# Mamba scan on one core: the last column of each state is kept by transfers of SyncE instead of copies of ScalarE

## The chip, the core and the metric

The kernel runs on one core of a Trainium2 chip. A core has five engines, each with its own instruction stream: TensorE (PE in the profile), VectorE (DVE), ScalarE (ACT), GpSimd (POOL) and SyncE (SP), which here only issues transfers. They order their work among themselves by semaphores. Transfers (DMAs) run on 16 DMA engines that the core's queues share. The metric is the device time of one execution in microseconds (us).

## What is computed

The reference is two layers over 2 x 1024 tokens of width 512: attention, a clustered dense layer, a Mamba block (selective scan), and a mixture of small experts, each with layer norms and a residual. The change touches the scan alone:

```python
def step(h, inp):
    x_t, dt_t, B_t, C_t = inp
    dA = jnp.exp(dt_t[..., None] * A)                           # 1024 channels x 16 states
    dBx = dt_t[..., None] * B_t[:, None, :] * x_t[..., None]
    h = dA * h + dBx
    y = jnp.einsum('bdn,bn->bd', h, C_t)
    return (h, y)
```

## The kernel before

The scan stage splits the 2 x 1024 tokens into four blocks k of 512 (BLK) and the 1024 channels into eight tiles m of 128 partitions. One tile of one block is a turn T = 8k + m; in it the 16 states n are scanned one after another. Blocks 0 and 1 are the first sequence, 2 and 3 the second. Blocks 0 and 2 start from zero, blocks 1 and 3 from what the block before left: so in blocks 0 and 2 (`keeps(k)`) the last column of each scanned state, 128 x 1 numbers, is kept in `state[:, m, n]`, 256 columns in all.

Every engine has its program written out by hand, in order. Of one state n in a turn:

- ScalarE forms exp(dt A) into one of three PSUM slots (line 1325); VectorE (line 1456, two states at once) or GpSimd (line 1370, for four of the 16) forms the product dt B x into `dbx`.
- VectorE scans (line 1482) into `hs[:, n % RING, :]`, a ring of RING = 4 places, and counts up the semaphore `h`.
- GpSimd multiplies the scanned state by C into `hc` (line 1382), and TensorE adds the 16 of them up in PSUM (line 1160).
- In blocks 0 and 2, ScalarE copies column 511 of the ring's place into `state` (`keep_state`, line 1281), right behind an exponential, three states late, and counts up `carry`.

A scan that overwrites a place of the ring waits for the `hc` product and, by `carried`, for the copy of the state that was there four scans ago. The first four scans of a turn wait for the copies of the turn before, the first of blocks 1 and 3 too.

Beside this, the turn holds the projections of the next block (TensorE), its convolution (VectorE, line 1423), and the step sizes of the next turn, which go from TensorE (line 1152) through ScalarE (1265 to 1269) to VectorE (1431). After the last state the sum is gated (line 1439).

SyncE's program is, in each turn: load two weight tiles of 256 KB for a later turn (`load`, lines 1037 and 1041, each behind a wait for an earlier projection), then store the y of the turn before, 256 KB (`store`, line 1063, behind the wait for its gate). In the last turn of a block it also does `broadcast`: B and C of the next block (`bcT`, 64 KB) go to DRAM (line 1073), and after that has landed they come back in eight parts, each of four rows copied to all 128 partitions, 1 MB each (line 1086), of which the even parts are B and the odd ones C; each part waits until its rows in `bcb` are no more read. All transfers of this stage are on SyncE's one queue.

Of the kernel before, what the change touches and what calls it, by code (L numbers as in the profile page):

```python
# [18 lines left out]
ds = bass.ds  # L19
# [7 lines left out]
BLK = 512  # L27
# [87 lines left out]
def from_on(count, n):  # L115

    return not isinstance(count, int) or count >= n
# [773 lines left out]
NS = 16  # L891
# [23 lines left out]
def col(t, m, n=None):  # L915

    if n is not None:
        return tile(t, m)[:, n:n + 1]
    return t[:, m:m + 1] if isinstance(m, int) else t[:, ds(m, 1)]
# [30 lines left out]
def scan_stage(nc, ctx, ps, keep, work, xnT, weights_in, w_in, bc, x2_out, y_out):  # L950
# [7 lines left out]
    r = semaphores(nc, ctx, "r", "a neg dt_ones")  # L958
    i1 = semaphores(nc, ctx, "n", "masked st1 ag1 ln1 rs1 up x2 st2 ag2 ln2 rs2 xn tr ev store")
    s = semaphores(nc, ctx, "m", "wx0 wx1 wz0 wz1 px padded head tap conv xc pz zs xw_sel xp sq mean lnx rsx "  # L960
                   "dt_in bc_sb bc_out dtm dt_sel skip_sel ab ex lg dts u u_ps skip da dbx dbp h carry hc ys gate tail y0 y1")
    bc_load = [ctx.enter_context(nc.semaphore(f"m_bc{i}")) for i in range(NBC)]
    wx, wz, y_store = (s.wx0, s.wx1), (s.wz0, s.wz1), (s.y0, s.y1)
    PY, PU, PDA, PXP, PX, PZ = 0, 1, 2, 5, 6, 7
    PDT = PMEAN = PX
    with ExitStack() as mem:
# [55 lines left out]
        def kind(k, m):  # L1022

            first, last = isinstance(m, int) and m == 0, isinstance(m, int) and m == MT - 1
            return k >= 0, k < NB - 1, (k >= 0 if first else k < NB - 1), first, last

        with nc.Block() as block:
            @block.sync
            def _(sp):
                def load(k, m, par):  # L1030

                    T = k * MT + m
                    _, px, pz, first, _ = kind(k, m)
                    if px:
                        if from_on(T + MT, 2):
                            sp.wait_ge(s.px, T + MT - 1)
                        sp.dma_start(wxr[:, par, :, :], weight_tile(m)).then_inc(wx[par], 16)
                    if pz:
                        if from_on(T + MT - 1, 2):
                            sp.wait_ge(s.pz, T + MT - 2)  # L1040
                        sp.dma_start(wzr[:, 1 - par, :, :], weight_tile(2 * MT - 1 if first else m + (MT - 1))).then_inc(wz[1 - par], 16)

                def weight_tile(i):
                    return w_in[i] if isinstance(i, int) else w_in[ds(i, 1), :, :, :].rearrange("a p c n -> (a p) c n")

                def turn(k, m, par):
                    scans, px, _, first, last = kind(k, m)
                    if last and px:
                        load(k + 1, 0, 0)
                    elif not last:  # L1050
                        load(k, m + 1, 1 - par)
                    if scans and from_on(k * MT + m, 1):
                        store(k, m, par)
                    if last and px:
                        broadcast(k + 1)

                def store(k, m, par):

                    first = isinstance(m, int) and m == 0
                    sp.wait_ge(s.gate, k * MT + m)  # L1060
                    kb, mb = (k - 1, MT - 1) if first else (k, m - 1)
                    dst = y_out[kb, :, mb, :] if isinstance(mb, int) else y_out[kb, :, ds(mb, 1), :].rearrange("p a n -> p (a n)")
                    sp.dma_start(dst, yo[:, 1 - par, :]).then_inc(y_store[1 - par], 16)

                def broadcast(j):

                    sp.wait_ge(s.bc_sb, j + 1)
                    if j == 0:
                        sp.wait_ge(i1.store, 16 * NB)
                    if j:  # L1070
                        for q in bc_load:
                            sp.wait_ge(q, 16 * j)
                    sp.dma_start(bc[:, :], bcT[RK:NX, :]).then_inc(s.bc_out, 16)
                    sp.wait_ge(s.bc_out, 16 * (j + 1))
                    for i in range(NBC):
                        n = (i // 2) * ROWS_AT_ONCE
                        row = (i % 2) * NS + n
                        if j:

                            before = j * MT - 1  # L1080
                            if i % 2:
                                sp.wait_ge(s.hc, before * NS + n + ROWS_AT_ONCE)
                            else:
                                sp.wait_ge(s.dbx, before * (NS - NPD) + drives(n + ROWS_AT_ONCE))
                                sp.wait_ge(s.dbp, before * NPD + pool_drives(n + ROWS_AT_ONCE))
                        sp.dma_start(bcb[:, row:row + ROWS_AT_ONCE, :], bc[row:row + ROWS_AT_ONCE, :].unsqueeze(0)
                                     .broadcast_to([P, ROWS_AT_ONCE, BLK])).then_inc(bc_load[i], 16)

                def x2_tile(i):
                    t = i - X2_LAG  # L1090
                    if 0 <= t and t % TB == TB - 1:
                        sp.wait_ge(i1.x2, t + 1)
                        sp.dma_start(x2_out[t // TB].rearrange("(t p) d -> p t d", p=P),
                                     x2[:, t + 1 - TB:t + 1, :]).then_inc(i1.store, 16)

                load(-1, 0, 0)
                start(x2_tile, turn)
                for k in range(NB):
                    turns(sp, k, turn)
                sp.wait_ge(i1.store, 16 * NB)  # L1100
                store(NB, 0, 0)
                for q in y_store:
                    sp.wait_ge(q, 16 * NB * MT // 2)
# [110 lines left out]
            def _(act):  # L1214
# [60 lines left out]
                        act.wait_ge(s.dbx, T * (NS - NPD))  # L1275
                    act.activation(u, u_sb[:], ACT.Copy).then_inc(s.u_ps, 1)  # L1276

                def keep_state(T, m, n):

                    act.wait_ge(s.h, T * NS + n + 1)  # L1280
                    act.activation(col(state, m, n), hs[:, n % RING, BLK - 1:BLK], ACT.Copy).then_inc(s.carry, 1)

                def turn(k, m, par):
                    T = k * MT + m
                    scans, px, pz, first, last = kind(k, m)
                    for n in range(NS):
# [33 lines left out]
                        if scans:  # L1320
                            if n == 0:
                                act.wait_ge(s.dts, T + 1)
                            if n >= DA_BACK[n] or from_on(T, 1):
                                act.wait_ge(s.h, T * NS + n + 1 - DA_BACK[n])
                            act.activation(ps[:, PDA + DA_SLOT[n], :], dts[:, par, :], ACT.Exp,  # L1325
                                           scale=col(na, m, n)).then_inc(s.da, 1)
                            if n < RING - 1:
                                if keeps((k - 1) if first else k) and from_on(T, 1):
                                    keep_state(T - 1, MT - 1 if first else m - 1, NS + n + 1 - RING)
                            elif keeps(k):  # L1330
                                keep_state(T, m, n + 1 - RING)

                def x2_tile(i):
                    if i < T2:
# [71 lines left out]
            def _(dve):  # L1406
# [52 lines left out]
                def turn(k, m, par):  # L1459
# [3 lines left out]
                    for n in range(NS):  # L1463
                        if scans:
                            if n == 0:
                                dve.wait_ge(s.u_ps, T + 1)
                                if k == 0 and first:
                                    dve.wait_ge(i1.ev, T2)
                                drive(k, m, par, 0)
                            if n % 2 and n + 1 < NS and n + 1 not in POOL_DRIVES:  # L1470
                                drive(k, m, par, n + 1)
                            dve.wait_ge(s.da, T * NS + n + 1)
                            if n in POOL_DRIVES:
                                dve.wait_ge(s.dbp, T * NPD + pool_drives(n + 1))
                            else:
                                dve.wait_ge(s.dbx, T * (NS - NPD) + drives(n + 1))
                            if n >= RING or from_on(T, 1):
                                dve.wait_ge(s.hc, T * NS + n + 1 - RING)
                            kept = carried(k, m, n)
                            if kept is not None:  # L1480
                                dve.wait_ge(s.carry, kept)
                            dve.tensor_tensor_scan(hs[:, n % RING, :], ps[:, PDA + DA_SLOT[n], :], dbx[:, n % RING, :],  # L1482
                                                   0.0 if zero_start else col(state, m, n), ALU.mult, ALU.add).then_inc(s.h, 1)
                        if px and n == 0:
# [68 lines left out]
def carried(k, m, n):  # L1553

    first = isinstance(m, int) and m == 0
    if not keeps((k - 1) if first and n < RING else k):
        return None
    return k // SPB * (SPB - 1) * MT * NS + (k % SPB * MT + m) * NS + n + 1 - RING


NE = 8
# [345 lines left out]
```

## Time and profile before

| | us |
|---|---|
| median of 3 runs | 2366.74 (2362.43 to 2368.13) |
| the profiled execution, its time | 2363.01 |
| its span in the trace | 2361.2 |
| VectorE busy | 1693.3 (72%) |
| TensorE busy | 1951.7 (83%; ends of its pipelined products are modelled) |
| ScalarE busy | 1170.0 (50%) |
| GpSimd busy | 986.5 (42%) |

The scan's turns run from about 1172 to 2122 us: block 0 from 1172, block 1 from 1409, block 2 from 1655, block 3 from 1894. The stages before (attention, dense layer) and behind (out projection, experts) are not touched.

How to read the rows below. A row of a table of windows gives a stretch (start and end in us), its length, then for PE, PEld, DVE, ACT and POOL the busy us with the count of instructions in brackets, then the granted TensorE clock (1.00 is full), the DMA engines' busy share and GB/s. A row of waits gives who waited (engine, tile, line) for whom, the total us, how often, and the longest. A row of the timeline gives start, duration, engine, line, operation, out<-in, how many were merged, and in square brackets the idle time before it and who ended it. A row of transfers gives out<-in, the queue, how many, the size of one and the median us from issue to landing. A group of the page gives busy us and mean ns of one, then the idle time of the engine just before them.

### The profile page before, as it was taken

How to read it: one execution, taken by the hardware profiler on the slowest of the kernel's cores; microseconds unless marked ns; L12 is line 12 of the kernel's file. 1: busy time of each engine (PE TensorE's matmuls, PEld its weight loads, DVE VectorE, ACT ScalarE, POOL GpSimd, SP SyncE). 2: the span in 40 equal slices, each digit the busy share in tenths (PEclk: the TensorE clock that was granted, in tenths of full speed). 3: DMA queues.
4: the chain of work that ended last, by engine and by line, in shares of the span. 5: the costliest groups of instructions: out<-in, count | busy, mean ns of one | idle time of the engine just before them, and what ended most of it. 6: DMA issues, size and time to landing. Idle time of an engine off the chain costs nothing. (4 is left out here: it accounts for less than half of the span.)

```text
span 2361.2 us, 29384 instructions
## 1 busy us (share of the span) xinstructions
PE 1951.7 (83%) x7500; PEld 823.3 (35%) x7500; DVE 1693.3 (72%) x2531; ACT 1170.0 (50%) x2435; POOL 986.5 (42%) x775
## 2 busy tenths in 40 slices
PE   5489898898988938957888889888888877767997
PEld 3234343343433314533333323333333322223553
DVE  5467575565665605766499989998999989983554
ACT  3055564545645542225677666665776654431111
POOL 1000000000000001112199989998999889981121
PEclk9699999999999978978899999999999988998999
DMA  4451442514415043202320031001300130004120
GB/s 148 67 86 35 71 84 41 86 35 72 86 25 86 7 112 101 64 32 72 150 79 27 27 125 64 27 27 67 131 27 27 41 125 9 9 13 179 72 76 27
DMA packets 75335, 155.67 MB, mean 66 GB/s; under 512 B 13167, under 2 KB 26223, under 8 KB 70464
## 3 DMA queue, kind: packets, MB, share of 16 engines
q1 hardware_dynamic: 75199, 154.07, 25.0%
q8 instruction: 60, 0.98, 0.2%
q14 instruction: 76, 0.61, 0.1%
HBM read 119.47 MB, written 34.08 MB: 65 GB/s over the span
## 5 line engine op out<-in xcount | busy, mean ns | idle before, releaser
L1382 POOL TENSOR_TENSOR hc<-hs,work 128x512 f32<-128x512 f32 x512 | 671.1, 1330 | 87.4 <-DVE hs L1482 79.3
L1160 PE MATMUL ps<-hc,identity 128*128 128x512 f32 x1024 | 553.9, 650 | 108.9 <-POOL hc L1382 99.5
L519 ACT ACTIVATE probs<-ps 128x512 f32<-128x512 f32 (+1 forms) x608 | 316.6, 577 | 320.0 <-PE ps L429 168.5
L1325 ACT ACTIVATE ps<-dts,na 128x512 f32<-128x512 f32 x512 | 346.9, 684 | 207.7 <-DVE hs L1482 205.9
L1160 PEld LDWEIGHTS ps<-hc,identity 128*128 128x128 f32 x1024 | 186.4, 200 | 458.3 <-POOL hc L1382 314.6
L1482 DVE TENSOR_TENSOR_SCAN hs<-ps,state,dbx 128x512 f32<-128x512 f32 x256 | 316.5, 1267 | 15.2 <-ACT ps L1325 11.4
L635 POOL TENSOR_TENSOR t_sin<-q_swap,cos_sin 128x512 f32<-128x512 f32 x32 | 41.6, 1301 | 682.8 <-DVE q_swap L556 682.8
L1482 DVE TENSOR_TENSOR_SCAN hs<-ps,dbx 128x512 f32<-128x512 f32 x256 | 304.3, 1208 | 14.9 <-ACT ps L1325 6.5
L393 PE MATMUL ps<-k,q 96*128 96x512 bf16 (+3 forms) x768 | 237.5, 349 | 81.9 <-DMA q<-split_parts 73.1
L593 DVE TENSOR_REDUCE mx<-ps 128x1 f32<-128x512 f32 (+3 forms) x432 | 271.1, 665 | 32.9 <-PE ps L393 17.3
L593 DVE TENSOR_REDUCE nm<-ps 128x1 f32<-128x384 f32 (+3 forms) x176 | 107.2, 640 | 241.2 <-PE ps L396 240.0
L1456 DVE TENSOR_TENSOR dbx<-ps,work 128x1024 f32<-128x1024 f32 x192 | 230.3, 1200 | 12.0 <-ACT ps L1276 12.0
L426 PE MATMUL ps<-q,k 99*128 99x512 bf16 (+3 forms) x768 | 217.1, 337 | 14.0 <-issue 4.8
L360 PE MATMUL ps<-xnT,w 128*128 128x512 f32 (+1 forms) x384 | 200.7, 615 | 10.0 <-DMA w<-in_w_qkv 5.5
L440 PE MATMUL ps<-probs,va 128*32 128x512 f32 (+3 forms) x1536 | 162.9, 507 | 5.2 <-ACT probs L519 4.7
L393 PEld LDWEIGHTS ps<-k,q 96*128 96x128 bf16 x768 | 78.3, 103 | 244.3 <-DVE mx L593 92.8
L1370 POOL TENSOR_TENSOR dbx<-u_sb,work 128x512 f32<-128x512 f32 x128 | 162.4, 1269 | 0.0
L818 POOL TENSOR_TENSOR work<-x_sb,up 128x512 f32<-128x512 f32 x16 | 20.2, 1263 | 271.1 <-DVE up L852 271.1
L1652 PE MATMUL ps<-t_wo,t_y 128*128 128x512 f32 x256 | 114.2, 600 | 21.7 <-DMA t_y<-y_d 21.7
L1138 PE MATMUL ps<-scan_in,wzr 128*128 128x512 f32 x256 | 131.3, 608 | 0.0
L1124 PE MATMUL ps<-scan_in,wxr 128*128 128x512 f32 x256 | 119.2, 609 | 2.7 <-ACT scan_in L1342 2.7
L426 PEld LDWEIGHTS ps<-q,k 99*128 99x128 bf16 x768 | 74.3, 100 | 116.8 <-ACT probs L519 55.3
(178 smaller groups left out, 2415.5 us busy)
## 6 DMA issues: line engine op xcount, KB each, us to landing
work<-bc_d SPq DMA_DIRECT2D x32, 1024.0 KB, 10.9
split_parts<-parts SPq DMA_DIRECT2D x32, 384.0 KB, 4.8
k<-split_parts SPq DMA_DIRECT2D x48, 256.0 KB, 8.7
q<-split_parts SPq DMA_DIRECT2D x48, 256.0 KB, 8.6
wxr<-in_w_in SPq DMA_DIRECT2D x32, 256.0 KB, 2.7
wzr<-in_w_in SPq DMA_DIRECT2D x32, 256.0 KB, 2.6
y_d<-yo SPq DMA_DIRECT2D x32, 256.0 KB, 2.1
t_y<-y_d SPq DMA_DIRECT2D x4, 2048.0 KB, 10.5
```

Source lines behind the costliest of these rows:

```text
L360: mm = pe.matmul(pr_ps, w3[:, par, w, k, :], xnT[:, k, tokens(base, tb)], start=(k == 0), stop=(k == KC - 1))
L393: mm = pe.matmul(bank[:, y * w:y * w + w], q6[0:QK, head, i * P:i * P + P], k6[0:QK, head, BLK * p:BLK * p + w], start=True, stop=not diag)
L426: mm = pe.matmul(slot[:, y * w:y * w + w], k6[:, head, j * P:j * P + P], q6[:, head, hi - w:hi], start=True, stop=not diag)
L440: mm = pe.matmul(o_ps[VW * h:VW * h + VW, lo:hi], va[:, j, VW * h:VW * h + VW], probs[:, j % 2, h, lo:hi], start=(j == 0), stop=(n in COPY ...
L519: act.activation(probs[:, j % 2, h:h + heads, hi - w:hi], st_ps[u % SLOTS][:, 0:heads * w].rearrange("p (x n) -> p x n", x=heads), ACT.Exp ...
L593: dve.tensor_reduce(out, bank[:, 0:heads * w].rearrange("p (x n) -> p x n", x=heads), AX.X, ALU.max, negate=True).then_inc(a.max_rd, 1)
L1160: pe.matmul(ps[:, PY, :], keep.ident[:], hc[:, n % HC_RING, :], start=False, stop=(n == NS - 1)).then_inc(s.ys, 1)
L1325: act.activation(ps[:, PDA + DA_SLOT[n], :], dts[:, par, :], ACT.Exp, scale=col(na, m, n)).then_inc(s.da, 1)
L1370: pool.tensor_tensor(dbx[:, n % RING, :], u_sb[:], bcb[:, n, :], ALU.mult).then_inc(s.dbp, 1)
L1382: pool.tensor_tensor(hc[:, n % HC_RING, :], hs[:, n % RING, :], bcb[:, NS + n, :], ALU.mult).then_inc(s.hc, 1)
L1456: dve.tensor_tensor(dbx[:, n % RING:n % RING + 2, :], u.unsqueeze(1).broadcast_to([P, 2, BLK]), bcb[:, n:n + 2, :], ALU.mult).then_inc(s.d ...
L1482: dve.tensor_tensor_scan(hs[:, n % RING, :], ps[:, PDA + DA_SLOT[n], :], dbx[:, n % RING, :], 0.0 if zero_start else col(state, m, n), ALU ...
```

## The change

SyncE keeps the columns: one transfer of 128 x 4 bytes from `hs` to `state` for each state of blocks 0 and 2, behind a wait for its scan. They are put between the transfers that SyncE had in the turn: states 0 to 3 ahead of the weight loads, 4 to 7 ahead of the store, 8 to 15 after it; in the last turn of a block 8 to 11 go ahead of the broadcast, 12 and 13 ahead of its part 6, and 14 and 15 ahead of part 7. There is one semaphore for each place of the ring in place of the one `carry`, and `carried` counts landings on it. ScalarE's copies are gone.

```diff
--- before.py
+++ after.py
@@ -958,8 +958,9 @@
     r = semaphores(nc, ctx, "r", "a neg dt_ones")
     i1 = semaphores(nc, ctx, "n", "masked st1 ag1 ln1 rs1 up x2 st2 ag2 ln2 rs2 xn tr ev store")
     s = semaphores(nc, ctx, "m", "wx0 wx1 wz0 wz1 px padded head tap conv xc pz zs xw_sel xp sq mean lnx rsx "
-                   "dt_in bc_sb bc_out dtm dt_sel skip_sel ab ex lg dts u u_ps skip da dbx dbp h carry hc ys gate tail y0 y1")
+                   "dt_in bc_sb bc_out dtm dt_sel skip_sel ab ex lg dts u u_ps skip da dbx dbp h carry0 carry1 carry2 carry3 hc ys gate tail y0 y1")
     bc_load = [ctx.enter_context(nc.semaphore(f"m_bc{i}")) for i in range(NBC)]
+    carry = (s.carry0, s.carry1, s.carry2, s.carry3)
     wx, wz, y_store = (s.wx0, s.wx1), (s.wz0, s.wz1), (s.y0, s.y1)
     PY, PU, PDA, PXP, PX, PZ = 0, 1, 2, 5, 6, 7
     PDT = PMEAN = PX
@@ -1045,14 +1046,28 @@
 
                 def turn(k, m, par):
                     scans, px, _, first, last = kind(k, m)
+
+                    def keep_states(lo, hi):
+                        if not keeps(k):
+                            return
+                        for n in range(lo, hi):
+                            sp.wait_ge(s.h, (k * MT + m) * NS + n + 1)
+                            dst = state[:, m, n:n + 1] if isinstance(m, int) else state[:, ds(m, 1), n:n + 1].rearrange("p a n -> p (a n)")
+                            sp.dma_start(dst, hs[:, n % RING, BLK - 1:BLK]).then_inc(carry[n % RING], 16)
+
+                    keep_states(0, 4)
                     if last and px:
                         load(k + 1, 0, 0)
                     elif not last:
                         load(k, m + 1, 1 - par)
+                    keep_states(4, 8)
                     if scans and from_on(k * MT + m, 1):
                         store(k, m, par)
                     if last and px:
-                        broadcast(k + 1)
+                        keep_states(8, 12)
+                        broadcast(k + 1, keep_states)
+                    else:
+                        keep_states(8, NS)
 
                 def store(k, m, par):
 
@@ -1062,7 +1077,7 @@
                     dst = y_out[kb, :, mb, :] if isinstance(mb, int) else y_out[kb, :, ds(mb, 1), :].rearrange("p a n -> p (a n)")
                     sp.dma_start(dst, yo[:, 1 - par, :]).then_inc(y_store[1 - par], 16)
 
-                def broadcast(j):
+                def broadcast(j, keep_states):
 
                     sp.wait_ge(s.bc_sb, j + 1)
                     if j == 0:
@@ -1074,6 +1089,8 @@
                     sp.wait_ge(s.bc_out, 16 * (j + 1))
                     for i in range(NBC):
                         n = (i // 2) * ROWS_AT_ONCE
+                        if i >= NBC - 2:
+                            keep_states(12 + 2 * (i - NBC + 2), 14 + 2 * (i - NBC + 2))
                         row = (i % 2) * NS + n
                         if j:
 
@@ -1274,11 +1291,6 @@
                     if from_on(T, 1):
                         act.wait_ge(s.dbx, T * (NS - NPD))
                     act.activation(u, u_sb[:], ACT.Copy).then_inc(s.u_ps, 1)
-
-                def keep_state(T, m, n):
-
-                    act.wait_ge(s.h, T * NS + n + 1)
-                    act.activation(col(state, m, n), hs[:, n % RING, BLK - 1:BLK], ACT.Copy).then_inc(s.carry, 1)
 
                 def turn(k, m, par):
                     T = k * MT + m
@@ -1324,11 +1336,6 @@
                                 act.wait_ge(s.h, T * NS + n + 1 - DA_BACK[n])
                             act.activation(ps[:, PDA + DA_SLOT[n], :], dts[:, par, :], ACT.Exp,
                                            scale=col(na, m, n)).then_inc(s.da, 1)
-                            if n < RING - 1:
-                                if keeps((k - 1) if first else k) and from_on(T, 1):
-                                    keep_state(T - 1, MT - 1 if first else m - 1, NS + n + 1 - RING)
-                            elif keeps(k):
-                                keep_state(T, m, n + 1 - RING)
 
                 def x2_tile(i):
                     if i < T2:
@@ -1478,7 +1485,7 @@
                                 dve.wait_ge(s.hc, T * NS + n + 1 - RING)
                             kept = carried(k, m, n)
                             if kept is not None:
-                                dve.wait_ge(s.carry, kept)
+                                dve.wait_ge(carry[n % RING], kept)
                             dve.tensor_tensor_scan(hs[:, n % RING, :], ps[:, PDA + DA_SLOT[n], :], dbx[:, n % RING, :],
                                                    0.0 if zero_start else col(state, m, n), ALU.mult, ALU.add).then_inc(s.h, 1)
                         if px and n == 0:
@@ -1555,7 +1562,8 @@
     first = isinstance(m, int) and m == 0
     if not keeps((k - 1) if first and n < RING else k):
         return None
-    return k // SPB * (SPB - 1) * MT * NS + (k % SPB * MT + m) * NS + n + 1 - RING
+    rounds = NS // RING
+    return 16 * (k // SPB * (SPB - 1) * MT * rounds + (k % SPB * MT + m) * rounds + n // RING)
 
 
 NE = 8
```

## Rows read from the trace of the kernel before

**Rows 1.** Table of windows: all engines in block 0.
```profile
1172.10:1409.40 237.30, 209.84 (x437) 78.68 (x436) 226.51 (x217) 166.07 (x381) 218.03 (x168) 0.97 0.18 66
```

**Rows 2.** The page's groups: the scans that start from zero.
```profile
L1482 DVE TENSOR_TENSOR_SCAN hs<-ps,dbx 128x512 f32<-128x512 f32 x256 | 304.3, 1208 | 14.9 <-ACT ps L1325 6.5
```

**Rows 3.** Waits of VectorE: first two in block 0, last two in block 2.
```profile
DVE hs L1482 <- ACT ps L1325: 3.5, 6, 2.0
DVE hs L1482 <- ACT state L1281: 2.1, 4, 0.5
...
DVE hs L1482 <- ACT state L1281: 3.5, 6, 0.6
DVE hs L1482 <- ACT ps L1325: 3.0, 3, 2.2
```

**Rows 4.** Line 1281 (ns min/median/max), and ScalarE's timeline around one copy.
```profile
L1281 ACT ACTIVATE state<-hs x256: 185/187/210, 1174.0 to 1894.5; 128x1 f32 x80, 128x1 f32<-128x1 f32 x48
...
1303.19 0.19 ACT L1281 ACTIVATE state<-hs 128x1 f32 x1
1303.29 0.67 ACT L1325 ACTIVATE ps<-dts,na 128x512 f32<-128x512 f32 x1
```

**Rows 5.** Timeline of VectorE in a middle turn of block 0: scan 0, scans 3 and 4.
```profile
1286.37 1.22 DVE L1482 TENSOR_TENSOR_SCAN hs<-ps,dbx 128x512 f32<-128x512 f32 x1 [0.19 <-DVE dbx L1456]
...
1291.45 2.33 DVE L1482 TENSOR_TENSOR_SCAN hs<-ps,dbx 128x512 f32<-128x512 f32 x2
```

**Rows 6.** Line 307 of the attention, small transfers SBUF to SBUF: ns on SyncE, landing.
```profile
L307 SPq DMA_DIRECT2D q<-m_parts x48: 508/584/1475, 108.2 to 824.1; - x48
...
DMA to landing us min/median/max: 1.8/1.8/2.9
```

**Rows 7.** Timeline of SyncE: broadcast parts issued at four block starts, and a weight load.
```profile
1168.12 0.53 SPq L1086 DMA_DIRECT2D work<-bc_d  x1
1171.34 0.33 SPq L1041 DMA_DIRECT2D wzr<-in_w_in  x1
...
1401.96 0.48 SPq L1086 DMA_DIRECT2D work<-bc_d  x1
...
1651.53 0.32 SPq L1086 DMA_DIRECT2D work<-bc_d  x1
...
1886.54 0.45 SPq L1086 DMA_DIRECT2D work<-bc_d  x1
```

**Rows 8.** Transfers: the landing of each row of Rows 7, in that order.
```profile
work<-bc_d SPq DMA_DIRECT2D x1, 1024.0 KB, 18.7
wzr<-in_w_in SPq DMA_DIRECT2D x1, 256.0 KB, 16.7
...
work<-bc_d SPq DMA_DIRECT2D x1, 1024.0 KB, 14.7
...
work<-bc_d SPq DMA_DIRECT2D x1, 1024.0 KB, 15.6
...
work<-bc_d SPq DMA_DIRECT2D x1, 1024.0 KB, 14.4
```

**Rows 9.** Timeline of VectorE: a scan at the start of each block, 0 to 3.
```profile
1178.12 1.22 DVE L1482 TENSOR_TENSOR_SCAN hs<-ps,dbx 128x512 f32<-128x512 f32 x1 [0.32 <-ACT ps L1325]
...
1409.45 1.28 DVE L1482 TENSOR_TENSOR_SCAN hs<-ps,state,dbx 128x512 f32<-128x512 f32 x1
...
1659.85 2.32 DVE L1482 TENSOR_TENSOR_SCAN hs<-ps,dbx 128x512 f32<-128x512 f32 x2
...
1893.91 1.28 DVE L1482 TENSOR_TENSOR_SCAN hs<-ps,state,dbx 128x512 f32<-128x512 f32 x1
```

**Rows 10.** Windows at the start of block 1; VectorE's timeline in block 3.
```profile
1410.00:1415.00 5.00, 1.48 (x5) 0.41 (x3) 5.00 (x7) 4.36 (x7) 4.19 (x4) 0.89 1.00 423
1415.00:1420.00 5.00, 5.00 (x6) 2.06 (x7) 5.00 (x5) 4.52 (x11) 4.86 (x5) 0.50 1.03 423
...
1913.95 1.28 DVE L1482 TENSOR_TENSOR_SCAN hs<-ps,state,dbx 128x512 f32<-128x512 f32 x1 [3.07 <-ACT ps L1325]
```

## The prediction

> **What bounds the kernel now.** I read first the busy times of the scan's blocks. In block 0, the first that keeps states, VectorE is busy 226.5 of 237.3 us [rows 1]; GpSimd follows with 218.0 and ScalarE has 166.1. So VectorE sets the pace, and only what lengthens or shortens its waits can move the end. Next comes the group of the scans that start from zero, 256 of them, which are all scans of blocks 0 and 2: VectorE sat idle before them for 14.9 us in all [rows 2]. That is the most that any edit could win there. Then the waits of VectorE in the two blocks that keep states (0 and 2): scans waited 3.5 us on the exponentials and 2.1 us on the copies in block 0, 3.0 and 3.5 us in block 2 [rows 3]. The longest single waits on an exponential, 2.0 and 2.2 us, stand in the last turn of each block, where ScalarE itself waits for TensorE's norm chain; a copy less doesn't shorten those. What copies could be behind is therefore 3.5 + 2.1 + 3.0 + 3.5 - 2.0 - 2.2 = 7.9 us.
>
> **What is removed.** 256 copies of a 128x1 column, 187 ns each [rows 4], 47.9 us of ScalarE. But they overlap their neighbours: a copy starts at 1303.19 and the next exponential at 1303.29, so one holds up ScalarE's line by about 0.10 us. A wait of a scan on ScalarE has at most two copies in the chain before it, so 0.2 us of each is theirs: 19 waits were named in these blocks, two of them the long ones, so 17 x 0.2 = 3.4 us at most if all of them are of that kind. I take a gain of **2.5 us**, with bounds 0 and 7.9.
>
> **What is added, in a turn away from the block's ends.** Sixteen transfers of 512 bytes, each with a wait on the scan in front, on SyncE. The trace has none of this size; the only other small transfers from SBUF to SBUF that repeat are those of the maxima, 8 KB each: 0.58 us of SyncE to issue, 1.8 us (longest 2.9) from issue to landing [rows 6]. So a column lands between 1.8 and 0.6 + 2.9 = 3.5 us after its scan, and I take 2.5, as these are nearer to the median than to the longest. The ring has four places, and scan n+4 waits for the column of scan n. In a steady turn scan 0 starts at 1286.37 and ends at 1287.59; scans 3 and 4 are the pair at 1291.45, so scan 4 starts near 1292.6 [rows 5]. That is 5.0 us from the end of one to the start of the other. 2.5 us fit in, even 3.5 do; cost **0**, hidden by three scans and one product of VectorE. If that cover were gone, each of the four rounds of the ring in a turn would lengthen by what is missing. SyncE itself is busy for 16 x 0.58 = 9.3 us in a turn of 29.7 (a block's 237.3 us over eight tiles, [rows 1]), beside the three transfers that it has now.
>
> What stands behind the new waits on SyncE's queue: the weight loads for the next turn, which now come after scan 3, and the store of y, which now comes after scan 7. The weights are not read until the next turn's start, over 20 us later; the store's buffer is not written until two turns on. Cost 0. The waits inside the loads (for a projection of an earlier turn) are long met by then.
>
> **What is added at the block's ends.** Here the transfers meet the broadcast: eight transfers of 1 MB each, that copy B and C of the next block to all partitions, on the same queue of SyncE. They take long: the last one of the first broadcast is issued at 1168.12 [rows 7] and lands 18.7 us later [rows 8], at 1186.8. Whether a small transfer can pass them is shown by a weight load: issued at 1171.34, it lands 16.7 us later, at 1188.0, just behind the broadcast. So what is issued behind the broadcast lands behind it, and a column does too. I take for a column the landing of the broadcast's part in front of it and 0.2 us more. The scans that wait stand in [rows 9].
> - Start of block 0: scans 0 to 3 are kept behind all eight parts. Scan 4, at 1178.12, waits until 1186.8 + 0.2: 8.9 us.
> - Start of block 1: the kept columns 12 and 13 of block 0's last tile go behind parts 0 to 5. Part 5 was issued at 1401.96 and lands 14.7 us later, at 1416.7. Scan 0 of block 1, at 1409.45, waits for column 12: 7.4 us. Columns 14 and 15 go behind part 6, 1 MB later, which is some 2.4 us (two weight loads of 256 KB each, the witness and the one before it, took from 1186.8 to 1188.0). Scan 2 comes two scans and a product after scan 0, some 3.6 us, so nothing is added.
> - Start of block 2: as in block 0. The last part, issued at 1651.53, lands at 1667.1; scan 4 is the second of the pair at 1659.85, near 1661.0: 6.3 us.
> - Start of block 3: as in block 1. Part 5, issued at 1886.54, lands at 1900.9; scan 0 at 1893.91: 7.2 us.
>
> In sum **29.8 us**. All of it falls on VectorE, the engine that bounds, and nothing later can give it back: after a stall the other engines are ahead of VectorE, whose own idle time in the rest of the block is a few us in all [rows 3]. What is late next: in-turn work behind scan 4, which shifts as one. The landings bound each wait to about 1 us, so 26 to 34.
>
> A stall also leaves TensorE idle. TensorE was busy for 1.48 us of the five from 1410 to 1415, and from 1415 to 1420 the granted clock stood at 0.50, the lower level (1.2 GHz) [rows 10]; after such a gap in block 3 a scan then waited 3.07 us on ScalarE, whose step sizes came late from TensorE. Blocks 1 and 3 have this gap already. Blocks 0 and 2 would get it anew; price 0 to 3.1 us each. I take a quarter, 0.8 each, since VectorE was busy for all five us from 1415 to 1420 under that clock [rows 10]: **1.6 us**.
>
> **Sum.** 29.8 + 1.6 - 2.5 = +28.9 us. The profiled execution took 2363.0 us, so it would take 2391.9. The median of the runs shown is 3.7 us above that execution; on it the change gives 2366.7 + 28.9 = 2395.6. I give 2395.
>
> On the queue the Trainium skill, page "DMA: Bandwidth & Descriptors", section "Queues, rings and completion order", says that each of the 16 engines consumes its ring in order, but that completion is not first in, first out per issuing engine: a later transfer may finish before an earlier one. By the first half the columns wait as above, 2395; by the second they might not, 2364, which is rival A below. The landings in the trace bear out the first.
>
> **Rivals.**
> A. *The columns pass the broadcast.* Were a transfer of 512 bytes free to complete ahead of the megabytes in its queue, it would land in 1.8 to 3.5 us at the block's ends too, the four stalls vanish, and only ScalarE's relief is left: 2366.7 - 2.5 = 2364, not slower than before. It decides in this direction if a column issued at about 1173.5 has landed before 1178.1. Against it speaks the weight load that landed in 16.7 us, and the broadcasts that land one after another; for it only that no transfer of 4 bytes per partition is in the trace. Chance 0.08.
> B. *The ring is too short everywhere.* 128 pieces of 4 bytes may take longer than 32 pieces of 256. From a landing of some 4.4 us on (5.0 less the issue), every round of four scans lengthens. At 5.4 us it would be 1.0 us x 4 rounds x 16 turns = 64 us on top: 2459. Against it: the rows of the maxima at 1.8, longest 2.9. Chance 0.09. The Trainium skill (same page, "Specifications") says that pieces under 512 B make the engine read, modify and write, which speaks against the change; no row here has a piece of 4 bytes from SBUF.
> C. *The stalls are partly given back*, as ScalarE and GpSimd start the rest of the turn with work done ahead, and half of the 29.8 us proves absorbed: 2366.7 + 14.9 - 2.5 = 2379. VectorE has no idle time in which to absorb it [rows 1], so 0.05.
> That ScalarE's copies stay on, or that the end is elsewhere, can't be: the copies are taken out of its program.
>
> **How the numbers follow.** Forecast 0.78, A 0.08, B 0.09, C 0.05. The forecast's own range is 2366.7 + 26 - 7.9 = 2385 to 2366.7 + 34 + 6.2 = 2407. For 8 in 10 I reach just past C at the lower end, and above to a ring that is short by a fraction of a us in some turns (0.2 us x 64 rounds = 13): 2378 to 2420. A measurement of this kernel tells some 0.3%, 7.1 us, from no change. Faster by more needs A with nearly all of the 7.9 us won: 0.02. Within it: the rest of A and a little of C: 0.08. Slower: 0.90.
>
> **What would show it.** In the profile after: no copies at line 1281 any more and ScalarE busy some 48 us less; 256 small transfers into state with a median landing near 2 us and a longest of about 14 us; VectorE's waits on them exactly four long ones, at scan 4 of blocks 0 and 2 and scan 0 of blocks 1 and 3, of 6 to 9 us each; the turns in a block's middle as long as now or 0.2 us shorter. The prediction is wrong if those four waits are missing (A), or if steady turns grow (B).

## The result: 1% slower, by four waits behind the broadcast

The changed kernel takes 2388.6 us (median of 4, 2386.7 to 2391.9) against 2365.7 of the kernel before in the same runs: a ratio of 1.0099 (95% interval 1.0082 to 1.0117), 23 us more. A second set gave 2385.0 against 2363.8, 1.0087 (1.0070 to 1.0103).

The timeline of VectorE in the changed kernel has four long waits on a column, at the scans of [rows 9]; the idle time before the scan and its releaser stand in brackets:

```profile
1191.72 1.22 DVE L1489 TENSOR_TENSOR_SCAN hs<-ps,dbx 128x512 f32<-128x512 f32 x1 [9.58 <-DMA state<-hs]
...
1428.13 1.28 DVE L1489 TENSOR_TENSOR_SCAN hs<-ps,state,dbx 128x512 f32<-128x512 f32 x1 [7.11 <-DMA state<-hs]
...
1684.95 1.22 DVE L1489 TENSOR_TENSOR_SCAN hs<-ps,dbx 128x512 f32<-128x512 f32 x1 [5.77 <-DMA state<-hs]
...
1924.60 1.28 DVE L1489 TENSOR_TENSOR_SCAN hs<-ps,state,dbx 128x512 f32<-128x512 f32 x1 [8.73 <-DMA state<-hs]
```

There is no other wait on a column in the whole trace. The groups of the page, which answer [rows 2], show the same from another side: idle time before the scans that start from zero went from 14.9 to 27.7 us, before the others from 15.2 to 28.8. That is 26.4 us more in all, the 31.2 us of the four waits less 4.8 us by which other waits became shorter.

```profile
L1489 DVE TENSOR_TENSOR_SCAN hs<-ps,state,dbx 128x512 f32<-128x512 f32 x256 | 317.6, 1274 | 28.8 <-DMA state<-hs 15.8
...
L1489 DVE TENSOR_TENSOR_SCAN hs<-ps,dbx 128x512 f32<-128x512 f32 x256 | 303.8, 1212 | 27.7 <-DMA state<-hs 15.4
```

The new line of SyncE, 1056 (ns of one issue as min, median, max; then us from issue to landing), answers [rows 6]:

```profile
L1056 SPq DMA_DIRECT2D state<-hs x256: 485/487/749, 1177.7 to 1912.2; - x128
...
DMA to landing us min/median/max: 1.7/1.7/15.4
```

A column lands in 1.7 us as a rule and in 15.4 us at worst: the same small transfer, with megabytes in front of it. The 16 that meet the broadcast took 6.2 to 15.4 us (median 13.2), and the first behind a part landed 0.2 us after that part.

For the sums below I take the scan stage from the start of its first scan to the end of its last gate, and the blocks from first scan to first scan, all from the timeline of VectorE. Before: 947.6 us (blocks 237.3, 245.3, 239.1, 225.8). After: 972.4 us (251.7, 244.8, 251.7, 224.2). A second profile of each gave 947.4 and 972.1, so the stage's length holds to a few tenths. The profiled executions themselves differ by 28.9 us, but 4.3 of these lie ahead of the first scan (1172.1 before, 1176.4 after; 1170.6 and 1170.2 in the second profiles) and have nothing to do with the change. The stage grew by **24.8 us**.

### The profile page after: what moved, and what is told of

It is laid out like the page before. It is cut to its first block and busy times, and to the rows that moved or that the text cites. A ratio compares the mean times of both kernels' runs of the same rounds, so it can differ in the third digit from the quotient of the medians.

```text
span 2389.8 us, 29456 instructions
## 1 busy us (share of the span) xinstructions
PE 1952.6 (82%) x7500; PEld 824.7 (35%) x7500; DVE 1692.4 (71%) x2531; ACT 1144.5 (48%) x2179; POOL 987.3 (41%) x775
## 5 line engine op out<-in xcount | busy, mean ns | idle before, releaser
L1489 DVE TENSOR_TENSOR_SCAN hs<-ps,state,dbx 128x512 f32<-128x512 f32 x256 | 317.6, 1274 | 28.8 <-DMA state<-hs 15.8
L1489 DVE TENSOR_TENSOR_SCAN hs<-ps,dbx 128x512 f32<-128x512 f32 x256 | 303.8, 1212 | 27.7 <-DMA state<-hs 15.4
```

## The experiments

The theory: a column waits because it stands behind the broadcast's megabytes in SyncE's queue; all of the loss is these waits, each worth its full length; in steady turns the transfers are hidden; and ScalarE's relief gives back a little. The rivals: the DMA engines are full, whatever the queue; the transfers also cost something in steady turns; the stalls are partly given back.

**Mix: 16 copies, 240 transfers.** The columns that meet the broadcast go back to ScalarE.

```diff
+def at_end(first, last, n):
+    return first and n < 4 or last and n >= 12
 SyncE:   for n in range(lo, hi):
+             if at_end(first, last, n): continue
 ScalarE: the copy of state n, behind the exponential of n + 3, where at_end; it adds 16 to carry[n % RING]
```

> As the changed kernel, but those 16 columns are ScalarE's copies again; the other 240 stay transfers. If the whole loss is the four waits: they are gone and the relief stays, 2360 to 2362, a little faster than before. If transfers cost something in the turns in between too: more than 2365.

Measured: 2358.2 against 2363.2 us, ratio 0.9986 (0.9976 to 0.9996); the stage 944.6 us. The four waits are gone; one is left, at scan 8 of block 0, whose place held state 4, transferred behind the broadcast's end and two weight loads:

```profile
DVE hs L1502 <- DMA state<-hs: 2.9, 1, 2.9
```

So the other 240 transfers hold up no scan but this one, and nearly the whole loss sat in 16 of 256 columns. What is left of a price in the turns in between stands in the second table below.

**Mix with 24 copies.** `n < 8` in place of `n < 4` above.

> As the mix of 16 copies and 240 transfers, but in the first tile of blocks 0 and 2 the first eight states are ScalarE's copies (24 copies in all). The mix had one wait left, 2.9 us on a transfer at scan 8 of block 0, behind the broadcast and two weight loads. If that wait is worth what it measures: 2358 - 3 = 2355, scan stage 941 to 942 us. If it was noise of one profile or is given back: 2358.

Measured: 2359.5 against 2360.8 us, 0.9991 (0.9981 to 1.0002); no wait on a column; the stage 941.8 us, 2.8 less than the 944.6 of the mix with 16, as expected. The time expected, 2355, did not come: the time of the whole kernel can't tell the two mixes apart, the stage's length can.

**Nothing kept.** Neither copies nor transfers nor waits for them.

```diff
-                        if not keeps(k):
-                            return
-                        for n in range(lo, hi):
+                        for n in ():
...
-                            if kept is not None:
+                            if False:
```

> Nothing is kept: neither copies nor transfers, and no scan waits for either; the state is set to zero once, so blocks 1 and 3 scan from zero. What is left is ScalarE's relief alone. By the prediction's term of 2.5 us: 2365.7 - 2.5 = 2363. By the block lengths of the changed kernel's trace (block 0 and 2 are 2.3 and 1.9 us shorter than before once their two long waits are taken off, blocks 1 and 3 are 0.6 and 1.6 shorter): 2365.7 - 4 to - 6 = 2360 to 2362. By the rival that the relief is nothing and the stalls of 31.2 us were partly given back: 2365.7.

Measured: 2355.4 against 2363.2 us, 0.9968 (0.9955 to 0.9982); the stage 938.1 us. More than either theory gave: 9.5 us less than before in the stage. The mix with 24 copies stands 3.7 us above it, and the timelines of VectorE show where. Turns 1 to 6 of blocks 0 and 2 took 342.27 us in all here and 343.34 in the mix. The last turns of blocks 1 and 2 took 36.5 and 36.1 us here, 37.4 and 37.5 in the mix: in each of them scan 11 waits on an exponential, 1.09 and 0.48 us here, 2.08 and 2.28 in the mix. The same wait, in block 0, was 1.47 us in one profile of the changed kernel and 0.48 in the other. So 1.1 of the 3.7 us belong to the edit, and 2.3 can't be put down to it.

**Copies and transfers.** Both are done; the transfers go to a second tile that nothing reads, and the scans wait for both.

```diff
+        state2 = sb("state2", [P, MT, NS])
-                            dst = state[:, m, n:n + 1] ...
+                            dst = state2[:, m, n:n + 1] ...
+                            keep_state(T, m, n + 1 - RING)     # ScalarE, as before, on s.copied
+                                dve.wait_ge(s.copied, copied_by(k, m, n))
```

> All 256 columns are copied by ScalarE as before, and all are transferred by SyncE as in the changed kernel, into a second tile that nothing reads; the scans wait for both. So the stalls without the relief. If stalls cost in full what was waited (31.2 us): 2365.7 + 29 to 31 = 2395 to 2397. If part of the stalls is given back and the relief is nothing: 2388 as the changed kernel.

Measured: 2394.2 against 2363.2 us, 31.0 more, 1.0142 (1.0126 to 1.0157); the stage 975.6 us. The waits of VectorE's scans:

```profile
DVE hs L1501 <- DMA state<-hs: 31.0, 4, 9.5
...
DVE hs L1501 <- ACT state L1299: 6.0, 10, 0.6
```

Without the relief the same 31 us are waited and the time is 31 us longer. The stage is only 28.0 us longer than before: blocks 0 and 2, which hold the waits, are 31.0 us longer, and blocks 1 and 3 are 3.0 us shorter. Those 3.0 us are not stalls given back, as blocks 1 and 3 are 3.1 us shorter in the mix with 24 copies too, which has no stall. So the stalls are not given back by what ScalarE and GpSimd do ahead. With the waits taken off, this stage is 975.6 - 31.0 = 944.6, that of the changed kernel 972.4 - 31.2 = 941.2. The difference, **3.4 us**, is what taking off the copies is worth by the stage's length.

**The 16 columns from ScalarE's queue.** As the mix, but `act.dma_start` in place of the copy.

> As the changed kernel, but the 16 columns that meet the broadcast (states 0 to 3 of the first tile and 12 to 15 of the last tile of blocks 0 and 2) are transferred from ScalarE's queue, each where ScalarE's copy stood. If a column waits because it stands behind the broadcast in SyncE's queue: the four waits vanish or fall under 2 us each, 2360 to 2366. If it waits because the 16 DMA engines are full, whatever the queue: four waits of 6 to 9 us stay, 2388.

Measured: 2373.0 against 2363.2 us, 1.0048 (1.0035 to 1.0062); the stage 958.4 us. Neither of the two. VectorE waited 15.3 us in 12 waits, half of the 31.2. The transfers of the 16 columns, from issue to landing, and the packets (pieces that the DMA engines moved) of SyncE's queue, q1, and of ScalarE's, q10, from 1178.0 to 1180.3, with their count, MB and share of the engines' time:

```profile
DMA to landing us min/median/max: 6.0/7.5/10.8
...
q1 hardware_dynamic: 134, 0.97, 99.6%
q10 hardware_dynamic: 129, 0.00, 3.2%
```

From a queue of its own a column passes part of the broadcast: the first one landed at 1181.34, ahead of three parts that had been issued before it and landed from 1182.22 to 1187.36. It doesn't pass the traffic itself (7.5 us against 1.7). The two rows of packets show why: while the first column ran, one of its pieces of 4 bytes went for each piece of the broadcast, so that its 128 pieces took as long as 1 MB. The Trainium skill (page "DMA: Bandwidth & Descriptors", section "Queues, rings and completion order") says that an engine takes turns between the queues that have work for it, a packet at a time; these counts agree with turns, and don't show how many pieces make one.

Both theories hold in part, but not half and half. In blocks 0 and 2, where ScalarE issued the first two columns 0.04 us after their scans, the waits fell from 15.4 to 6.0 us (7.3 with one that ended as a column landed, though the profile puts it down to GpSimd): there the order in the queue makes more than half of the loss, and the full engines the rest. The other 9.3 us lie at the starts of blocks 1 and 3 and may have another cause: ScalarE issued columns 12 to 15 only 3.3 to 5.6 us after their scans, behind its exponentials, and each wait is shorter than that delay. Whether they would go with an earlier issue was not run.

**Two parts fewer in front.** At the starts of blocks 1 and 3 the columns 12 and 13 go ahead of the broadcast's part 4.

```diff
-                        if i >= NBC - 2:
-                            keep_states(12 + 2 * (i - NBC + 2), 14 + 2 * (i - NBC + 2))
+                        if i in (4, 6):
+                            keep_states(8 + i, 10 + i)
```

> As the changed kernel, but at the starts of blocks 1 and 3 the kept states 12 and 13 go ahead of the broadcast's part 4 in place of part 6, and 14 and 15 stay ahead of part 6. Two parts of 1 MB fewer stand in front of the columns. If each costs 2.4 us: the waits of scan 0 fall from 7.1 and 8.7 us to 2.2 and 3.8, a new one of 1 to 2 us comes at scan 2 for state 14, and the time falls by 6 to 8 us to 2381. The waits at blocks 0 and 2 stay, 9.6 and 5.8. If the place in the queue doesn't matter: 2388.

Measured: 2379.9 against 2360.8 us, 1.0071 (1.0053 to 1.0090); the stage 965.6 us. At blocks 0 and 2 the waits stayed, with 8.92 and 6.24 us. The others in the timeline:

```profile
1418.67 1.28 DVE L1489 TENSOR_TENSOR_SCAN hs<-ps,state,dbx 128x512 f32<-128x512 f32 x1 [2.73 <-DMA state<-hs]
1423.77 1.28 DVE L1489 TENSOR_TENSOR_SCAN hs<-ps,state,dbx 128x512 f32<-128x512 f32 x1 [1.48 <-DMA state<-hs]
...
1912.14 1.28 DVE L1489 TENSOR_TENSOR_SCAN hs<-ps,state,dbx 128x512 f32<-128x512 f32 x1 [3.70 <-DMA state<-hs]
1917.26 1.28 DVE L1489 TENSOR_TENSOR_SCAN hs<-ps,state,dbx 128x512 f32<-128x512 f32 x1 [1.53 <-DMA state<-hs]
```

The waits of scan 0 fell from 7.1 to 2.7 and from 8.7 to 3.7, by 4.4 and 5.0 us for two parts: 2.2 to 2.5 us a MB (2.0 to 2.5 against the waits of 7.6 and 7.7 us in the second profile of the changed kernel). The new waits of 1.5 us came where they were expected, at scan 2. The place in the queue sets the price.

**Broadcast cut in pieces.** All columns are transfers; parts 0 to 3 go first, the rest between or behind the columns.

```diff
 SyncE's turn:                                       SyncE's broadcast:
+  keep_states(0, 2)                                 +  parts(j, 0, 4)
+  if keeps(k) and first: parts(k, 4, 6)             +  if not keeps(j):
+  keep_states(2, 4)                                 +      keep_states(12, NS)
+  if keeps(k) and first: parts(k, 6, NBC)           +      parts(j, 4, NBC)
```

> All 256 columns stay SyncE's transfers, but the broadcast is cut: its parts 0 to 3 go first; at the starts of blocks 0 and 2 parts 4 and 5 follow the kept states 0 and 1, parts 6 and 7 the states 2 and 3; at the starts of blocks 1 and 3 states 12 to 15 go ahead of parts 4 to 7. If a column waits for the megabytes in front of it in its queue: the four waits fall from 31.2 us in all to some 4 to 6 (0 at blocks 0 and 2, 0.5 on scans 6 or 7, 2.2 at blocks 1 and 3), and the time to 2360 to 2364. If it waits for the broadcast as a whole: as the changed kernel, 2388.

Measured: 2373.0 against 2360.8 us, 1.0049 (1.0035 to 1.0064); the stage 955.4 us. The waits fell only to 14.9 us, in six. Those at the starts of blocks 0 and 1:

```profile
1180.87 1.22 DVE L1499 TENSOR_TENSOR_SCAN hs<-ps,dbx 128x512 f32<-128x512 f32 x1 [2.63 <-DMA state<-hs]
1187.23 1.23 DVE L1499 TENSOR_TENSOR_SCAN hs<-ps,dbx 128x512 f32<-128x512 f32 x1 [2.25 <-DMA state<-hs]
...
1412.27 1.28 DVE L1499 TENSOR_TENSOR_SCAN hs<-ps,state,dbx 128x512 f32<-128x512 f32 x1 [2.77 <-DMA state<-hs]
```

Block 1's wait came near what was expected (2.2 there). In block 0 my expectation was wrong: the columns behind the later parts waited in their turn, at two later scans, so the pieces only moved a third of the waits along. The queue has to move 8 MB while columns come one each 1.8 us, wherever the cuts are.

**Issued two scans later.** Each column waits for scan n+2, which takes most of the cover away.

```diff
-                            sp.wait_ge(s.h, (k * MT + m) * NS + n + 1)
+                            sp.wait_ge(s.h, (k * MT + m) * NS + min(n + 3, NS))
```

> As the changed kernel, but SyncE issues the transfer of state n only after scan n+2 (after the turn's last scan for states 14 and 15), so that some 1.6 to 2.8 us are left to the scan that needs the place, in place of 5.0. A column needs about 0.1 + 0.5 + 1.7 = 2.3 us from its release to its landing. If the 5.0 us of cover are what makes the steady turns cost nothing: short waits of 0.2 to 0.7 us at some six scans of a turn, 2 to 3 us a turn, 2388 + 25 to 45 = 2415 to 2435. If the landing isn't on the path at all: 2388.

Measured: 2420.9 against 2360.8 us, 1.0250 (1.0234 to 1.0267); the stage 1005.9 us, 33.5 longer than that of the changed kernel. VectorE's waits:

```profile
DVE hs L1489 <- DMA state<-hs: 55.7, 33, 11.4
...
DVE dbx L1463 <- DMA work<-bc_d: 9.1, 2, 4.7
```

Waits on columns are 24.5 us longer than the 31.2: 18.0 us are 29 short ones within the turns, and the four at the blocks' ends grew to 37.7. The 9.1 us are waits on the broadcast, which itself stands behind the late columns in SyncE's program; the same two products waited 3.3 us each on ScalarE in the changed kernel, so only 2.5 us of them are new. The other 6.5 us are no waits on transfers. Turns 1 to 6 of blocks 0 and 2 grew by 20.8 us, but their 25 waits on columns measure 15.8. VectorE was busy 4.5 us longer in them, though its scans took no longer (155.5 us in block 0, summed, against 155.1): they overlap less. So the cover of 5.0 us [rows 5] is what makes a steady turn nearly free, and with about 2 us of it left two scans a turn wait. I had expected six shorter ones.

**All kernels together.** Waits on columns are from VectorE's waits; us.

| kernel | waits on columns | stage | stage less these waits |
|---|---|---|---|
| changed kernel | 31.2 | 972.4 | 941.2 |
| two parts fewer in front | 24.6 | 965.6 | 941.0 |
| 16 columns from ScalarE's queue | 15.3 | 958.4 | 943.1 |
| broadcast cut in pieces | 14.9 | 955.4 | 940.5 |
| mix, 16 copies | 2.9 | 944.6 | 941.7 |
| mix, 24 copies | 0 | 941.8 | 941.8 |
| issued two scans later | 55.7 | 1005.9 | 950.2 |
| copies and transfers | 31.0 | 975.6 | 944.6 |
| nothing kept | - | 938.1 | 938.1 |
| before | - | 947.6 | 947.6 |

In the first six kernels, which differ in where the transfers stand, what is left is 940.5 to 943.1 us: there each microsecond waited costs about one. It doesn't hold for the many short waits of the seventh, which cost more than they measure.

The turns away from the blocks' ends show the price of copies and transfers more finely, as their mean repeats to 0.002 us between two profiles of one kernel. It is taken over turns 1 to 6 of blocks 0 and 2, from one scan 0 to the next in the timelines of VectorE.

| kernel | copies | transfers | mean turn, us |
|---|---|---|---|
| nothing kept | no | no | 28.52 |
| changed kernel | no | yes | 28.60 |
| before | yes | no | 28.81 |
| copies and transfers | yes | yes | 28.93 |

With their waits, the 16 transfers of a turn cost about 0.1 us (0.08 without copies, 0.12 beside them), and the 16 copies 0.3 us (0.29 and 0.33). So the transfers in steady turns are not quite free, but stay under 2 us for all 16 turns. The copies come to 4.6 to 5.2 us over 16 turns; the 3.4 us by the stage's length hold also the waits of the last turns, which vary.

The two kernels taken a second time, whose results stand at the top:

> The kernel before, unchanged, for a second profile. From the first scan to the last gate the scan stage took 947.6 us in its first profile; the kernels with transfers took 941 to 942 once the waits on columns are taken off, which is 6.3 us less, while the same kernel with the copies left on took 944.7. If the 6.3 us are ScalarE's relief and shorter waits in blocks 1 and 3: 947 to 948 again, and blocks 1 and 3 245.3 and 225.8. If the stage's length varies from one execution to the next by 2 to 3 us: 944 to 946.

> The changed kernel, unchanged, for a second profile and more times beside the kernel before. 31 us of waits on columns again, and the stage 972 us, if both repeat; the time 23 us above the kernel before.

The unchanged kernel came to 2362.3 against 2363.8 us of the same kernel in other runs, 0.9996 (0.9986 to 1.0006), and the stage to 947.4 with blocks of 237.2, 245.3, 239.1 and 225.8 us: so the lengths of this kernel's blocks don't vary by microseconds. Of the 6.4 us by which the changed kernel's stage, less its waits, is shorter, only the 2.1 in blocks 1 and 3 are in question (the section on the prediction comes to them). The changed kernel waited 30.6 us on columns again.

## Why the prediction was right, and where its terms were off

The time, 2388.6, lies in the range of 2378 to 2420 and 6 us below the 2395 forecast; the sum was +28.9 and 23.0 was measured (24.8 in the stage).

**The four waits at the blocks' ends: right, step by step.** Forecast 8.9, 7.4, 6.3 and 7.2 us, 29.8 in all; measured 9.58, 7.11, 5.77 and 8.73, 31.2 (9.18, 7.62, 6.08 and 7.70 in the second profile). They came at the scans named. The landings of the parts [rows 7, 8] were enough to work them out.

**That the stalls are not given back: right.** With copies and transfers together, blocks 0 and 2 grew by 31.0 us for 31.0 waited, and the first six kernels of the table show about one for one. Rival C falls.

**Rival A falls too**: no column passed the broadcast in the changed kernel. Only in another queue did columns pass part of it, and even there it took 6.0 us or more, not 1.7.

**Steady turns: right, rival B falls.** 2.5 us from scan to landing were taken, 0.49 + 1.7 = 2.2 measured. 128 pieces of 4 bytes land as soon as the 8 KB of [rows 6]; of the reading, modifying and writing of pieces under 512 B that the forecast cited from the Trainium skill (page "DMA: Bandwidth & Descriptors", section "Specifications"), no cost is to be seen in the landing. The term of 0 was a little low: the transfers cost about 0.1 us a turn.

**ScalarE's relief: the mechanism was right, the size too low.** 2.5 us were taken, with 3.4 as the value if every wait had two copies before it. In the changed kernel blocks 0 and 2, less their two waits each, are 237.34 - (251.69 - 9.58 - 7.11) = 2.34 and 239.14 - (251.72 - 5.77 - 8.73) = 1.92 us shorter than before, 4.3 in all. A turn away from the blocks' ends is 0.21 us shorter (28.81 to 28.60). That looks like the two copies of 0.10 us that [rows 4] gave for a wait, but it is luck: the copies were worth 0.3 us a turn and the transfers cost 0.1 us, so one term was too low, one was put at nothing, and they partly cancel.

**TensorE's clock: this term did not come.** 1.6 us were put on for blocks 0 and 2. In block 2 the granted clock stayed at 1.00 for 10 us after the stall (1685 to 1695). In block 0 it fell, but VectorE was busy right through it. Windows of the changed kernel at the start of block 0 (columns as in [rows 1]):

```profile
1187.00:1192.00 5.00, 0.67 (x2) 0.00 (x0) 0.28 (x1) 0.00 (x0) 0.00 (x0) 1.00 1.00 375
1192.00:1197.00 5.00, 2.65 (x3) 1.18 (x4) 5.00 (x5) 2.04 (x3) 3.00 (x3) 0.60 0.05 6
1197.00:1202.00 5.00, 5.00 (x7) 1.40 (x6) 5.00 (x6) 1.80 (x4) 4.05 (x3) 0.50 0.05 0
```

TensorE did 0.67 us of work from 1187 to 1192, the granted clock went to 0.60 and 0.50, and VectorE had its full 5.00 us in both windows. And in blocks 1 and 3, for which nothing had been put, the changed kernel was 0.6 and 1.6 us shorter. Part of this is the wait of [rows 10] on the step sizes: 3.07 us before, 1.84 in the changed kernel, 1.62 in the mix with 24 copies. In that mix TensorE came back to its higher clock (2.4 GHz) sooner after its gap of 6.93 us, which was as long before. In the kernel before the granted clock was 0.50, 0.50 and 0.64 in the three stretches of 2 us from 1900, in the mix 0.50, 0.85 and 1.00 from 1895. The six sums that begin in these stretches took 3.42 us in place of 4.86 (timeline of TensorE, first the kernel before, then the mix):

```profile
1901.18 4.86 PE L1160 MATMUL ps<-hc,identity 128*128 128x512 f32 x6
```

```profile
1896.23 3.42 PE L1179 MATMUL ps<-hc,identity 128*128 128x512 f32 x6
```

Why the low clock ended sooner is open. The wait at this place was 3.07 and 3.04 us in the two profiles of the kernel before, 1.84 and 2.26 in those of the changed kernel, 2.86 in the one that issues two scans later, and 1.44 to 2.12 in the other seven, with stalls and without, with copies and without. So it goes with no edit that was tried alone, and differs within one kernel; I don't count it as a gain of the change. But blocks 1 and 3 together, less their waits on columns, are shorter than before in all ten profiles of the other kernels, by 0.5 to 4.0 us, and why is open too.

Put together, the stage: + 31.2 (forecast 29.8) - 2.3 - 1.9 (forecast -2.5) - 0.6 - 1.6 (forecast +1.6) = +24.8, as measured. The miss of 4.1 us in the stage (5.9 in the medians) is the clock's term of 1.6, put on where nothing came, 2.1 that came in blocks 1 and 3 where nothing was put, and the relief that was taken 1.8 too low, partly undone by waits that were 1.4 us longer.

## What to carry to other kernels

Before a small transfer on whose landing an engine will wait is put on a queue, look at what else that queue carries at that moment, and not only at what it carries in a steady turn: here 240 of 256 transfers cost less than 2 us together and 16 cost 1%. The landing times of bulk transfers that are already in the trace give the price, here some 2.4 us for each MB in front, before anything is built. And an engine that is relieved but doesn't bound is worth only its share of the bounding engine's waits: 47.9 us of copies were worth 3.4 to 5.2.

## What the runs showed of the hardware that was not expected

- A second queue was only part of a way around a full set of DMA engines: a transfer of 512 bytes landed in 7.5 us (median; 6.0 to 10.8) beside the broadcast, against 1.7 us in steady turns and 13.2 (6.2 to 15.4) behind it in the same queue. While it ran, its pieces of 4 bytes and the broadcast's pieces went one for one (129 and 134 in 2.3 us).
- A transfer of 128 pieces of 4 bytes between two places of SBUF was issued in 0.49 us and landed in 1.7, as fast as 8 KB in pieces of 256 bytes (0.58 and 1.8).
- The time that TensorE needed for six equal sums after the same gap differed by 1.4 us between two kernels (4.86 and 3.42), as the clock came back at another point of them.
- Copies and transfers away from bulk traffic have small, steady prices in this kernel: 16 copies 0.3 us and 16 transfers 0.1 us of a turn of 28.5 us, in means that repeat to 0.002 us.
